# A sparse normalised convolution: the order of VectorE's slot, and group averages by shuffles instead of matrix products

## What was changed

VectorE's slot is rotated: it begins with the `residual` of the chunk before, then makes the transforms of chunk t+1 in two parts, `combine_inner` before the first `cross` and `combine_outer` after it. `threshold` goes behind the second `cross`. The group averages leave TensorE: two rounds of a shuffle by lane XOR 1 and XOR 2, each with an add, make the sum over four channels on VectorE, for the means after `compare` and for the variances in the next slot after `residual`. The matrix of averages, its load, the products and TensorE's waits for them go. `channel_stats` follows directly on `finish_tuples`.

```diff
-            def keep_means(n, p, b_set):
-                dve.wait_ge(group_mean, n + 1)
-                V.tensor_copy(params[:, p, 0:1], stat_cell(b_set, 0)).then_inc(mean_kept, 1)
-                V.tensor_scalar(params[:, p, 1:2], stat_cell(b_set, 0), -1.0, None, ALU.mult).then_inc(negmean_kept, 1)
+            def group_step_done(ins):
+                steps_made[0] += 1
+                ins.then_inc(group_step, 1)
+                dve.wait_ge(group_step, steps_made[0])
+            def group_sum(col):
+                for n, turned_by in enumerate((1, 2)):
+                    src = col if n == 0 else turn[:, 1:2]
+                    group_step_done(V.stream_shuffle(turn[:, 0:1], src, [lane ^ turned_by for lane in range(32)]))
+                    group_step_done(V.tensor_tensor(turn[:, n + 1:n + 2], src, turn[:, 0:1], ALU.add))
+            def keep_means(n, p):
+                dve.wait_ge(chan_stats, n + 1)
+                group_sum(cstat[:, 0:1])
+                V.tensor_scalar(params[:, p, 0:1], turn[:, 2:3], 1.0 / BLOCK, None, ALU.mult).then_inc(mean_kept, 1)
+                V.tensor_scalar(params[:, p, 1:2], turn[:, 2:3], -1.0 / BLOCK, None, ALU.mult).then_inc(negmean_kept, 1)
...
-            def keep_var(n, b_set):
-                dve.wait_ge(group_var, n + 1)
-                V.tensor_scalar(small[:, 2:3], stat_cell(b_set, 1), EPS, None, ALU.add).then_inc(var_eps, 1)
+            def keep_var(n):
+                dve.wait_ge(chan_var, n + 1)
+                group_sum(small[:, 1:2])
+                V.tensor_scalar(small[:, 2:3], turn[:, 2:3], 1.0 / BLOCK, EPS, ALU.mult, ALU.add).then_inc(var_eps, 1)
...
+            def combine_inner(c, i, p, k, lows):
                 dve.wait_ge(lo_done, lows)
+                dve.wait_ge(quad_done, QUADS * (c - 1))
+                v, (d0, d1, d2, d3) = transform(c, p, k)
+                V.tensor_tensor(v[:, 1], d1, d2, ALU.add)
+                V.tensor_tensor(v[:, 2], d2, d1, ALU.subtract)
+            def combine_outer(c, i, p, k):
+                v, (d0, d1, d2, d3) = transform(c, p, k)
+                V.tensor_tensor(v[:, 0], d0, d2, ALU.subtract)
+                V.tensor_tensor(v[:, 3], d3, d1, ALU.subtract).then_inc(v_done, QUADS)
...
             def slot(i, b, p, s, t):
...
+                if t > HEAD:
+                    residual(t - 1, *before(p, s))
+                if s == use_at(b) and more:
+                    keep_var(b + 1)
+                if t > HEAD and exists(t + 1):
+                    combine_inner(t + 1, *ahead(i, p, s, 1), t + 3 if exists(t + 2) else t + 2)
                 cross(t, 0)
+                if t > HEAD and exists(t + 1):
+                    combine_outer(t + 1, *ahead(i, p, s, 1))
+                if late:
+                    sparse(t + 3, *ahead(i, p, s, 3))
+                    keep_means(b + 1, 1 - p)
+                    low(t + 3, *ahead(i, p, s, 3))
                 if exists(t + 4):
                     compare(t + 4, *ahead(i, p, s, 4))
-                if s == means_at(b) and more:
-                    keep_means(b + 1, 1 - p, bank_set(p, s, -1))
+                if s == means_at(b) and more and not late:
+                    keep_means(b + 1, 1 - p)
                 if s == use_at(b) and more:
                     keep_scale(b + 1, 1 - p)
-                if exists(t + 3):
+                if exists(t + 3) and not late:
                     sparse(t + 3, *ahead(i, p, s, 3))
-                if exists(t + 4):
-                    threshold(t + 4, *ahead(i, p, s, 4))
                 if t == LAST:
                     last_residual(s, p, 0)
                 cross(t, 1)
-                if exists(t + 3):
+                if exists(t + 4):
+                    threshold(t + 4, *ahead(i, p, s, 4))
+                if exists(t + 3) and not late:
                     low(t + 3, *ahead(i, p, s, 3))
                 if s == means_at(b) - 1 and more:
                     finish_tuples(b + 1, sums_before(b + 2, 0))
-                if s == means_at(b) and more:
-                    keep_var(b + 1, bank_set(p, s, -1))
-                if exists(t + 2):
-                    dve.wait_ge(quad_done, QUADS * (t + 1))
-                    combine(t + 2, *ahead(i, p, s, 2), t + 4 if exists(t + 3) else t + 3)
-                if s == means_at(b) - 1 and more:
                     channel_stats()
                 if s == means_at(b) - 1 and exists(t + 2 * CHUNKS):
                     keep_shift(i + 1, p)
                 if t == LAST:
                     last_residual(s, p, 1)
-                else:
-                    residual(t, s, p)
...
         def _(pe):
...
-                if s == use_at(b) and more:
-                    pe.wait_ge(negmean_kept, b + 2)
-                    pe.wait_ge(var_eps, b + 2)
                 first_step(t, p, s, 1)
                 last_step(t, p, s, 0)
-                if s == means_at(b) and more:
-                    pe.wait_ge(even_done, t + 2)
-                    mean_products(b + 1, bank_set(p, s, -1))
                 second_step(t, p, s, 1)
...
                 last_step(t, p, s, 1)
-                if s == means_at(b) and more:
-                    var_product(b + 1, bank_set(p, s, -1))
```

More of the change, by code:

```diff
@@ L47, with conv_kernel @@
 MSCALE = 2.0 ** -13
-def conv_kernel(nc, x, weight, bias, ident, inject, avg_chan, out):
+def conv_kernel(nc, x, weight, bias, ident, inject, out):
     x_chan = x.rearrange("b c h w -> b c (h w)")
@@ L95, in conv_kernel @@
         inject_s = sb("inject_s", [P, P], F16)
-        avg_c = sb("avg_c", [P, P], F32)
+        turn = sb("turn", [P, 4], F32)
         bias_s = sb("bias_s", [P, 1], F32)
@@ L116, in conv_kernel @@
         w_trans = banks[:, :, :, :].rearrange("p a b n -> p (a b) n").bitcast(F16)
-        def stat_cell(b_set, n):
-            return banks[:, b_set, 0, TPIX + n:TPIX + n + 1]
         weight_space = v16[:, :, :, :, :, :].rearrange("p r v n h w -> p (r v n h w)").bitcast(F32)
@@ L185, in conv_kernel @@
         chan_stats = sem("chan_stats")
-        group_mean = sem("group_mean")
         mean_kept = sem("mean_kept")
@@ L190, in conv_kernel @@
         chan_var = sem("chan_var")
-        group_var = sem("group_var")
+        group_step = sem("group_step")
         var_eps = sem("var_eps")
@@ L290, in _ @@
             sp.dma_start(inject_s[:, :], inject).then_inc(consts_in, 16)
-            sp.dma_start(avg_c[:, :], avg_chan).then_inc(consts_in, 16)
             sp.wait_ge(x_loaded[0][CHUNKS - 2], 16)
@@ L606, in channel_stats @@
                 V.bn_aggr(out=cstat[:, :], in_=tuples[:, :, :].rearrange("p a b -> p (a b)")).then_inc(chan_stats, 1)
-            def keep_means(n, p, b_set):
-                dve.wait_ge(group_mean, n + 1)
-                V.tensor_copy(params[:, p, 0:1], stat_cell(b_set, 0)).then_inc(mean_kept, 1)
-                V.tensor_scalar(params[:, p, 1:2], stat_cell(b_set, 0), -1.0, None, ALU.mult).then_inc(negmean_kept, 1)
+            steps_made = [0]
+            def group_step_done(ins):
[12 more added lines that the diff above has]
+                V.tensor_scalar(params[:, p, 1:2], turn[:, 2:3], -1.0 / BLOCK, None, ALU.mult).then_inc(negmean_kept, 1)
                 dve.wait_ge(mean_kept, n + 1)
@@ L681, in low, with transform @@
                                        op0=ALU.mult, op1=ALU.subtract).then_inc(lo_done, 1)
-            def combine(c, i, p, k, lows):
-                dve.wait_ge(lo_done, lows)
[L687 to L692, removed]
+            def transform(c, p, k):
+                ring = (p * CHUNKS + k) % 2
+                d = [x16[:, :, k * CROWS + n:k * CROWS + n + CROWS - 1:2, :] for n in range(4)]
+                return v16[:, ring], d
+            def combine_inner(c, i, p, k, lows):
+                dve.wait_ge(lo_done, lows)
+                dve.wait_ge(quad_done, QUADS * (c - 1))
[6 more added lines that the diff above has]
+                V.tensor_tensor(v[:, 3], d3, d1, ALU.subtract).then_inc(v_done, QUADS)
             def combine_half(c, q):
@@ L802, in _ @@
             V.tensor_tensor(wlo32, wsp, whr, ALU.subtract).then_inc(w_rest, 1)
-            keep_means(0, 0, SETS - 1)
+            keep_means(0, 0)
             dve.wait_ge(w_rest, 1)
@@ L806, in _ @@
             dve.sem_inc(w_ready, 1)
-            keep_var(0, SETS - 1)
+            keep_var(0)
             compare(0, 0, 0, 0)
@@ L854, in _, with before, slot @@
             combine_half(3, 1)
-            def late_slot(i, b, p, s, t):
-                cross(t, 0)
-                sparse(t + 3, *ahead(i, p, s, 3))
-                keep_means(b + 1, 1 - p, bank_set(p, s, -1))
-                low(t + 3, *ahead(i, p, s, 3))
-                compare(t + 4, *ahead(i, p, s, 4))
-                cross(t, 1)
-                threshold(t + 4, *ahead(i, p, s, 4))
-                keep_var(b + 1, bank_set(p, s, -1))
-                dve.wait_ge(quad_done, QUADS * (t + 1))
-                combine(t + 2, *ahead(i, p, s, 2), t + 4)
```

(27 more changed lines are left out.)

## The computation

```python
def nm_sparsify_last(t, m=4, n=2):          # keep the 2 largest magnitudes of each 4 channels
    a = jnp.abs(t.reshape(-1, m))
    topv, _ = jax.lax.top_k(a, n)
    ...
def _gn(v, G=32, eps=1e-5):                 # groups of 4 channels, per image
    g = v.reshape(B_, G, C_ // G, H_, W_)
    m = jnp.mean(g, axis=(2, 3, 4), keepdims=True)
    s = jnp.var(g, axis=(2, 3, 4), keepdims=True)
    return ((g - m) / jnp.sqrt(s + eps)).reshape(v.shape)

# conv: sparsify the input and the weight, 3x3 convolution, add the bias
x = x + conv(_gn(x), weight, bias_p)
```

## The kernel as it stood

| | |
|---|---|
| median of 3 runs | 1907.21 us (1907.16 to 1907.46) |
| profiled execution, its own time | 1906.77 us |
| span of the profile | 1905.0 us |
| TensorE matmul busy | 1842.2 us, 97% |
| VectorE busy | 1791.7 us, 94% |
| ScalarE busy | 1393.7 us, 73% |
| GpSimd busy | 123.0 us, 6% |
| chain that ended last | TensorE 94%, VectorE 2%, ScalarE 1% |

### Its profile

The page is one execution under the profiler, slowest core; times in us unless marked ns, Lnnn a source line. Parts: engine busy times, 40 slices in busy tenths (PEclk is TensorE's granted clock), DMA queues, the critical chain, the costliest instruction groups (busy, mean ns, idle before and its releaser), DMA issues.

```text
span 1905.0 us, 25503 instructions
## 1 busy us (share of the span) xinstructions
PE 1842.2 (97%) x9727; PEld 952.7 (50%) x9727; DVE 1791.7 (94%) x1993; ACT 1393.7 (73%) x1689; POOL 123.0 (6%) x242
## 2 busy tenths in 40 slices
PE   1979999999999999999999999999999999999999
PEld 0435455555555555555555555555555555555554
DVE  8999999999999999999999999999999999999982
ACT  6877777777778777777777778777777777775542
POOL 1000000000000000000000000000000000000000
PEclk9989999999999999999999999999999999999999
DMA  7545555555555545555555555555555555553311
GB/s 274 189 151 200 173 190 188 169 189 179 189 179 186 190 170 190 183 187 187 174 189 173 191 184 182 191 172 190 178 187 186 181 189 169 189 170 125 131 74 78
DMA packets 162202, 336.40 MB, mean 177 GB/s; under 512 B 75744, under 2 KB 133216, under 8 KB 162080
## 3 DMA queue, kind: packets, MB, share of 16 engines
q0 software_dynamic: 32192, 205.08, 29.2%
q1 hardware_dynamic: 129888, 129.69, 22.6%
HBM read 206.24 MB, written 102.76 MB: 162 GB/s over the span
## 4 chain that ended last, share of the span: by engine, by line
PE 94%; DVE 2%; ACT 1%; issue 1%; DMA 1%; SPq 0%; POOL 0%; ACTq 0%; DVEq 0%; POOLq 0%
PE banks L928 91%; PE banks L985 2%; DMA xs<-x 1%; ACT junk L443 0%; DVE x L680 0%; ACT x L388 0%; DMA xb<-x 0%; SPq L277 0%; ACT xb L380 0%; DVE v L703 0%; DVE v L704 0%; DVE tmp L647 0%; DVE tmp L648 0%; DVE v L705 0%; POOL xs L322 0%
## 5 line engine op out<-in xcount | busy, mean ns | idle before, releaser
L928 PE MATMUL banks<-x,w_hi 128*128 128x444 f16 (+3 forms) x4032 | 834.5, 352 | 0.0
L928 PE MATMUL banks<-v,w_sum 128*128 128x444 f16 (+1 forms) x2688 | 585.0, 354 | 12.9 <-issue 10.2
L928 PEld LDWEIGHTS banks<-x,w_hi 128*128 128x128 f16 x4032 | 395.4, 98 | 367.7 <-issue 2.7
L443 ACT ACTIVATE junk<-xs,shift 128x1792 f16<-128x1792 f32 x216 | 384.2, 1779 | 43.5 <-DVE shift L565 35.6
L928 PEld LDWEIGHTS banks<-v,w_sum 128*128 128x128 f16 x2688 | 263.7, 99 | 256.2 <-issue 14.3
L417 ACT ACTIVATE xs<-banks,w_pow 128x448 f32<-128x448 f32 x224 | 139.9, 625 | 269.9 <-PE banks L985 269.8
L928 PE MATMUL banks<-v,w_lo 128*128 128x444 f16 (+1 forms) x1344 | 328.3, 353 | 2.8 <-ACT m L405 2.8
L928 PE MATMUL banks<-v,w_hi 128*128 128x444 f16 (+1 forms) x1344 | 328.6, 354 | 0.0
L680 DVE SCALAR_TENSOR_TENSOR x<-z,params,x 128x1792 f16<-128x1792 f32 x112 | 233.2, 2082 | 19.7 <-ACT x L388 19.5
L674 DVE SCALAR_TENSOR_TENSOR z<-xs,params,mask_c 128x1792 f32<-128x1792 f32 x112 | 232.8, 2078 | 0.0
L668 DVE TENSOR_TENSOR mask_b<-xb,tmp 128x1792 uint8<-128x1792 f32 x111 | 224.8, 2025 | 3.8
(11 more groups left out here) (90 smaller groups left out, 1224.8 us busy)
## 6 DMA issues: line engine op xcount, KB each, us to landing
xs<-x POOLq DMA_DIRECT2D x112, 896.0 KB, 4.8
xb<-x SPq DMA_DIRECT2D x444, 224.0 KB, 3.3
out<-xs POOLq DMA_DIRECT2D x111, 896.0 KB, 3.8
mask_c<-mask_b SPq DMA_DIRECT2D x448, 56.0 KB, 1.9
xs<-x SPq DMA_DIRECT2D x4, 224.0 KB, 4.0
v<-weight SPq DMA_DIRECT2D x1, 576.0 KB, 3.6
out<-xs POOLq DMA_DIRECT2D x1, 448.0 KB, 2.8
out<-xs SPq DMA_DIRECT2D x1, 448.0 KB, 2.5
```

Of the source, the lines that this page charges most:

```text
L443: nc.scalar.activation(junk[:, :], xs[:, p, pix(k)], ACT.Square if square else ACT.Identity, bias=shift[:, 0:1], scale=1.0, accum_out=sums ...
L928: return nc.tensor.matmul(dst[:, :, u:v], w, src[:, :, u + dx:v + dx], start=start, stop=stop, skip_group_check=True)
```

## Expected

TensorE was taken to set the pace, busy without a gap. Products and waits removed win 9.9 us; waits for the half sum over fourteen images lose 13.4 us, giving about 1911 us, range 1899 to 1920.

## Measured

The edit hardly moved the run time (+0.20%).

| | us |
|---|---|
| changed kernel, median of 17 runs | 1910.35 (1909.39 to 1911.32) |
| kernel before, median of 17 runs beside it | 1906.78 (1905.70 to 1907.46) |
| ratio | 1.0020, 95% interval 1.0012 to 1.0027 |
| span of the profile after | 1908.0 (before 1905.0) |

What follows compares the result with a forecast made beforehand.

Steps and rivals of the forecast that it cites:

- A time slower by over 0.2%: Whole kernel: slower than before by over 0.2%, chance 0.43; within 0.2% had 0.30, faster by over 0.2% had 0.27.
- What TensorE wins: TensorE's stream: the fp32 products and their waits leave it, worth 9.9 us at fifteen images.
- The new order: VectorE's slot: rotation does nothing; combine and residual follow the same quad either way, and the cross still comes in time.
- The wait for the half sum: TensorE's second inject after the slot following the means: steps delay the sparse pass 1.56 us, TensorE waits 0.76 us per image.
- The price of a shuffle: VectorE's eight steps per image: 0.2 us more waiting estimated if a shuffle is somewhat dearer than an add.
- The head: Start of the kernel: assumed unchanged, as was the tail.
- a fourteenth image: The sum of TensorE's waits: fourteen images were counted, making 13.4 us lost.

## Review

### Why the prediction was right, and which of its steps were wrong

The main cause: eight small VectorE steps per image, the shuffles and adds that make the group averages, stand ahead of the sparse pass. They delay it, ScalarE's chain starts later, and TensorE, whose work of half a chunk (a half slot) otherwise takes about 8.15 us, waits for ScalarE's copy of a half sum. With these steps left out the changed kernel took 1897.00 us instead of 1910.35: they cost 13.4 us. The other parts of the change win 9.7 us (1906.69 to 1897.00), and 3.6 us slower remain.

**The time.** 1911 us was forecast, with a range of 1899 to 1920, against 1910.35 us measured. The direction and the size were right. A time slower by over 0.2% was called likeliest; the ratio of 1.0020 lies on the border between that and no difference beyond 0.2%.

**What TensorE wins.** The forecast was 9.9 us for the two fp32 products per image and the waits for them. The sum holds, 9.7 us, but not its name. The products' own share is 4.2 us (1901.20 us with the products and the new order, 1897.00 us without both products and steps), 0.28 us for each of 15 images. The other 5.5 us were waits of TensorE for VectorE's `cross`, the step that corrects a stored product: in the trace of the kernel before, the two weight loads that need it in the slot of the means stood idle for 0.46 and 0.47 us. The new order, with one `cross` ahead of two of the four differences and sums and the other ahead of `threshold`, takes these away alone: 1901.20 us against 1906.69.

**The new order.** The prediction said that the rotation itself does nothing, since `cross` still comes in time. This is the step that failed: before the change `cross` had not come in time. The rotation is worth 5.5 us with the products in place, and with the shuffles in place much more: 1925.89 us in the old order, 1910.35 in the new, because in the old order the steps' delay reaches TensorE through `cross`, for which its matmuls stand idle 28.2 us in all, against 9.6 us in the kernel before. Without the new order the change would have cost 19.2 us.

**The wait for the half sum.** The forecast was 0.76 us per image, from a chain of 9.09 us between the start of the sparse pass and the end of the half sum. The chain took 9.11 us in the trace after, the sparse pass came 1.47 us later within its image where 1.56 was forecast, and the loss was 0.14 us in one slot and 0.63 us in the next. Thirteen images show it, not fourteen: 10.0 us. That mechanism was shown from the other side too: with the variance's steps moved behind the sparse pass and the scale a slot later, the same work, the kernel took 1902.62 us, and the half slot of 8.78 us took 8.15.

**The price of a shuffle.** A further 0.2 us per image, 2.8 us in all, was added in case a shuffle is dearer than an add. It is not: 0.151 to 0.155 us in the median against 0.159 us, so four steps take 0.78 us, as the dependent steps of the kernel before would have it.

**The head.** The start of the kernel, before its slots run steadily, was assumed unchanged. It grew by 1.6 to 1.7 us: the first inject, the product that ends a half slot, came at 66.85 us instead of 65.13, and at 65.26 us with the steps left out. In the head VectorE's work was serial and the products had run beside it: the variance was kept at 29.31 us before and at 30.93 us after. So about half of the net loss arises in the head, since in a steady image 0.77 us lost stand against 0.66 us won. The forecast's 13.4 us lost agree with the measured 13.4 us partly by luck: 2.8 us for dearer shuffles and a fourteenth image (0.8 us) were too much, and the head (1.6 us), 0.7 us in the first image's slots and 0.35 us in one later image were not in the sum. Head, first image, thirteen images and the one late image make 12.6 us, of the 12.7 us by which the profiles with and without the steps differ.

One image in the profile after lost 0.35 us more than the twelve others in the slot behind the means, and the same image did so in the run with the variance moved. In it VectorE stood idle for 0.28 us ahead of the `residual` that opens the slot of the means, and everything behind came later; what caused that idle time stays open.

### What to carry to other kernels

What small work moved off a saturated engine gives back can be lost again where it lands ahead of the operation from which the next full chain starts; here the variance's steps, put behind that operation together with the scale a slot later, made the kernel 7.7 us faster. Before giving a saved time the name of the instructions that leave, look for waits around them, in the weight loads too: more than half of what the change won on TensorE, 5.5 of 9.7 us, was a late operand that a new order mends alone. And of the variants measured with the whole computation, the best was the new order without the shuffles, at 1901.20 us.

### What the runs showed of the hardware

In the changed kernel a one-column fp32 shuffle on 128 partitions took 0.151 to 0.155 us in the median, the mask load in front of it 0.01 to 0.02 us, within the shuffle's own time, and a dependent shuffle or add started 0.18 to 0.21 us after the one before it. The Trainium skill, in "VectorE: DVE Perf Modes", section "The perf-mode tier table (the rule you actually need)", gives a shuffle of 2048 elements about 2400 ns at its only rate; an estimate from that page is some 1.2 ns for one column, so what was measured here is nearly all fixed cost. No run here has a long shuffle.

One fp32 product of 128x128 by one column, which the trace shows as two matmul records of 0.28 us together, lengthened TensorE's half slot by 0.13 to 0.14 us where nothing else waited (8.28 us against 8.15, in the run with the new order alone).
